# Two attentions and a routed feed-forward: constants loaded earlier, one-hots on three engines, two queues reordered

**Profiler page.** One profiled execution on the slowest core, in us unless ns is written; L12 is line 12 of the kernel. 1 busy time (PEld: TensorE's weight loads), 2 busy tenths in 40 slices (PEclk: granted clock), 3 DMA queues, 4 the chain that ended last, 5 costly groups with the idle time before them and its releaser, 6 DMA issues. The chain is left out here.

```text
span 1649.1 us, 38251 instructions
## 1 busy us (share of the span) xinstructions
PE 1390.4 (84%) x12994; PEld 1156.5 (70%) x12994; DVE 1177.1 (71%) x2828; ACT 924.1 (56%) x1991; POOL 1084.7 (66%) x826
## 2 busy tenths in 40 slices
PE   2788999999968876898998988705999999999996
PEld 2566777777646654666666665505999999999996
DVE  4577887878857881999999999747555556555553
ACT  0566777777743324666666665340555555655653
POOL 4867787777624540676777767605777777777773
PEclk7899999999999997999999999958999999999998
DMA  6674758576720006264554545096777787777774
GB/s 204 141 188 128 208 153 202 162 181 195 170 82 1 0 18 148 68 133 97 120 118 103 129 100 107 14 352 237 211 209 206 213 216 207 224 208 208 222 207 112
DMA packets 115619, 255.70 MB, mean 155 GB/s; under 512 B 14880, under 2 KB 74528, under 8 KB 109280
## 3 DMA queue, kind: packets, MB, share of 16 engines
q1 hardware_dynamic: 74832, 151.32, 35.3%
q0 software_dynamic: 37440, 102.26, 23.0%
q10 hardware_dynamic: 3280, 1.25, 0.3%
HBM read 193.70 MB, written 61.08 MB: 154 GB/s over the span
## 5 line engine op out<-in xcount | busy, mean ns | idle before, releaser
L1193 POOL TENSOR_TENSOR c_pr<-c_ex,c_rden 128x1024 f32<-128x1024 f32 x128 | 253.5, 1986 | 130.9 <-DVE c_rden L1250 130.4
L2015 PE MATMUL e_ps_y<-e_w_high,e_hT 128*128 128x256 f32 x1248 | 231.5, 285 | 12.2 <-DMA e_w_low<-weights_low,low_at 11.9
L1999 PE MATMUL e_ps_h<-e_rowsT,e_w_high 128*128 128x256 f32 x1248 | 238.6, 284 | 1.8 <-DMA e_w_low<-weights_low,low_at 1.8
L1832 ACT ACTIVATE e_h<-e_ps_h,e_b_now 128x256 f32<-128x256 f32 x312 | 129.4, 465 | 168.6 <-PE e_ps_h L1999 154.5
L333 ACT ACTIVATE a_pr<-a_masked,a_nmx 128x256 f32<-128x256 f32 x512 | 216.8, 498 | 2.9 <-DVE a_nmx L484 2.9
L1890 POOL DMA_INDIRECT e_w_low<-weights_low,low_at x156 | 161.7, 1037 | 63.2 <-issue 35.4
L1999 PEld LDWEIGHTS e_ps_h<-e_rowsT,e_w_high 128*128 128x128 f32 x1248 | 200.9, 192 | 2.3 <-issue 2.2
L2015 PEld LDWEIGHTS e_ps_y<-e_w_high,e_hT 128*128 128x128 f32 x1248 | 191.0, 189 | 15.9 <-issue 15.6
L484 DVE CUSTOM_DVE_ANT_0 a_masked<-a_ps_s,a_mask_f 128x256 f32<-128x256 f32 x512 | 186.3, 421 | 7.7 <-PE a_ps_s L648 4.2
L1936 DVE TENSOR_TENSOR e_hT<-e_h,e_hT 128x512 fp32r<-128x512 f32 x156 | 108.1, 693 | 112.2 <-ACT e_hT L1840 111.5
L1231 DVE TENSOR_REDUCE c_mxb<-c_ps_s 128x64 bf16<-128x1024 f32 x128 | 153.0, 1196 | 47.2 <-PE c_ps_s L1355 44.4
(11 more groups left out here) (229 smaller groups left out, 3138.1 us busy)
## 6 DMA issues: line engine op xcount, KB each, us to landing
a_w_whole<-in_w SPq DMA_DIRECT2D x16, 1024.0 KB, 7.5
weights_low<-a_w_low SPq DMA_DIRECT2D x16, 1024.0 KB, 5.5
w<-in_w SPq DMA_DIRECT2D x8, 2048.0 KB, 23.0
a_k_stacked<-k_parts SPq DMA_DIRECT2D x96, 128.0 KB, 11.0
c_k_stacked<-k_parts SPq DMA_DIRECT2D x96, 128.0 KB, 4.4
k_parts<-a_k_parts SPq DMA_DIRECT2D x16, 384.0 KB, 2.6
q_parts<-a_q_parts SPq DMA_DIRECT2D x16, 384.0 KB, 2.4
a_q_stacked<-q_parts SPq DMA_DIRECT2D x16, 384.0 KB, 9.3
```

Source lines behind the costliest of these rows:

```text
L1193: pool.tensor_tensor(pr[:, i, :, qs].rearrange("p h q -> p q h"), ex[:, i % 2, qs, :], rden[:, (2 * i + u) % DENS, :].unsqueeze(2).to_broa ...
L1832: last = act.activation(h[:, p % 2, i, :], ps_h[:, f, :], ACT.Relu, bias=b1[:, f:f + 1])
L1999: last = pe.matmul(ps_h[:, f, :], w1_pair((w_high, w_low)[a], p)[:, c, P * (f % 2):P * (f % 2 + 1)], rowsT[b][:, c, :], start=c == 0 and ( ...
L2015: last = pe.matmul(ps_y[:, t, :], hT[a][:, p % 2, i, P * t:P * (t + 1)], w2_pair((w_high, w_low)[b], p)[:, i, :], start=p == 0 and t == 0 ...
```

**Old kernel.**

| what | us |
|---|---|
| time, median of 3 runs (lowest to highest) | 1645.33 (1644.15 to 1646.8) |
| the profiled execution's own time | 1651.09 |
| its span in the profile | 1649.1 |
| busy: PE / DVE / POOL / ACT | 1390.4 / 1177.1 / 1084.7 / 924.1 |
| first attention, loads of the whole weights, issue to landing (median) | 7.4 |
| second attention, ACT loads the exp table | 648.6 to 649.9 |
| second attention, last logits copied by ACT | 1074.89 |
| route, first and last constant issued by ACT | 1076.25 and 1080.83 |
| route, ACT's first 16 rows normalized | 1083.57 to 1091.54 |
| route, one-hot loop, first VectorE operation to last | 1110.34 to 1140.38 |
| route, VectorE per chunk (0.8 + 1.2 + 1.83), GpSimd per chunk | 3.6 and 2.1 |
| experts, first gather issued by GpSimd | 1145.18 |

**Reference program.**

```python
# x [16,256,256], ctx [16,256,256], 16 heads of 16, 8 experts, 2 chosen per token
x = x + xattn0(layernorm(x), ctx, ctx, mask)     # softmax over keys, masked
x = x + channel_mix(layernorm(x))
x = x + xattn1(layernorm(x), ctx, ctx)           # softmax over the heads
xn = layernorm(x)
logits = xn @ router_w + router_b
scores, idx = top_k(logits, 2)
gates = softmax(scores)
for e in range(8):                               # dense form of the experts
    h = relu(xn @ W1[e] + b1[e])
    y = h @ W2[e] + b2[e]
    out += y * combine[e]                        # gate of e, 0 where not chosen
return x + out
```

**Change tried.** In the first attention SyncE's order within a batch becomes: context load, store and load of the expert weights, writes of the query and key parts, stacked reads. In the second attention ScalarE issues the loads of the nine constants after its third batch of rows; at the stage's end the Sqrt table is loaded, and the last value product and its copy move behind the logits of the last row tile but one. In `route` the constants are there already; the product with token numbers moves from VectorE to GpSimd, and the product with gates from GpSimd to ScalarE, as eight activations per chunk. The constants' buffers and their dictionary are created in `network`.

```diff
@@ -277,13 +277,13 @@
 
             def keep_stacks(b, par, more):
 
-                q.write(sp, b, par)
-                k.write(sp, b, par)
-                store_w(b - 2)
-                load_w(b - 1)
                 if more:
                     sp.wait_ge(v_ready, b)
                     load(b + 1, 1 - par)
+                store_w(b - 2)
+                load_w(b - 1)
+                q.write(sp, b, par)
+                k.write(sp, b, par)
                 sp.wait_ge(s_ps, 2 * U * (b - 1))
                 q.stack(sp, b, par)
                 k.stack(sp, b, par)
...
@@ -984,6 +984,7 @@
         e_ready, den_ready, rden_ready = sem("e_ready"), sem("den_ready"), sem("rden_ready")
         pr_ready, pv_done = sem("pr_ready"), sem("pv_done")
         oT_ready, y_ps, x_ready, mv_kept = sem("oT_ready"), sem("y_ps"), sem("x_ready"), sem("mv_kept")
+        constants_in = sem("constants_in")
         wr_in, wr_mean, wr_ready = sem("wr_in"), sem("wr_mean"), sem("wr_ready")
         row_ready, t_ps, xT_ready, l_ps, lg_ready = sem("row_ready"), sem("t_ps"), sem("xT_ready"), sem("l_ps"), sem("lg_ready")
         v_biased, x_biased = sem("v_biased"), sem("x_biased")
...
@@ -1113,6 +1114,8 @@
                 if b == 0:
                     step_v(0, 0)
             normalize(2)
+            for n, buf in kit.constants.items():
+                act.dma_start(buf[:, :], d[n]).then_inc(constants_in, 16)
 
             def take_parts(b, par, j):
                 k.take_part(act, b, par, j, k_ps, ps_k, bk)
...
@@ -1158,11 +1161,14 @@
 
             batches(act, body)
             take_logits(2 * B - 3)
-            take_o(2 * B - 1)
+            act.preload_act_table_set("sqrt_and_others")
             for j in (2 * B - 2, 2 * B - 1):
                 copy_row(j)
                 take_xT(j)
                 take_logits(j)
+                if j == 2 * B - 2:
+                    take_o(2 * B - 1)
+            act.wait_ge(constants_in, 16 * len(kit.constants))
 
         @block.gpsimd
         def _(pool):
...
@@ -1481,9 +1487,9 @@
             values(B - 1, 2, 1)
             pe.wait_ge(x_ready, 6 * B - 5)
             step_y(2 * B - 2)
-            values(B - 1, 3, 1)
             turn_row(2 * B - 2)
             logits(2 * B - 2)
+            values(B - 1, 3, 1)
             pe.wait_ge(x_ready, 6 * B - 2)
             step_y(2 * B - 1)
             turn_row(2 * B - 1)
...
@@ -1504,10 +1510,7 @@
         def sem(name):
             return ctx.enter_context(nc.semaphore("r_" + name))
 
-        br = sb("br", [P, E])
-        order = sb("order", [P, E])
-        tile_no = sb("tile_no", [P, SLOT_TILES])
-        before = sb("before", [P, P])
+        br, order, tile_no, before, lane_no, column_no, token_no, spare_no, part_no = kit.constants.values()
         before_b, ones_b = sb("before_b", [P, P], BF16), sb("ones_b", [P, P], BF16)
         ones = sb("ones", [P, NT])
         rstd, shift = sb("rstd", [P, 2, NT]), sb("shift", [P, 2, NT])
...
@@ -1524,28 +1527,24 @@
         slot_f, slot_i = sb("slot_f", [P, 2, NT]), sb("slot_i", [P, 2, NT], I32)
         column, lane = sb("column", [P, 2, NT]), sb("lane", [P, 2, NT])
         gate = sb("gate", [P, 2, NT])
-        lane_no, column_no = sb("lane_no", [P, P]), sb("column_no", [P, COLS])
-        token_no, spare_no = sb("token_no", [P, NT]), sb("spare_no", [P, COLS])
         at_lane, at_column = [sb(f"at_lane{i}", [P, CHUNK, P])[:, :, :] for i in range(2)], sb("at_column", [P, 2, 2, CHUNK, COLS])
         in_column = sb("in_column", [P, 2, CHUNK, COLS])
         spent = low[:, :, :].rearrange("p t e -> p (t e)")
         empty, token_f = spent[:, 0:COLS], spent[:, P:P + COLS]
         past = at_column[:, 0, 0, 0:E // RT, :].rearrange("p k c -> p (k c)").rearrange("p (t e) -> p t e", e=E)
         past_n = sb("past_n", [P, SLOT_TILES])
-        part_no, low_at = sb("part_no", [P, W_PARTS]), sb("low_at", [P, SLOT_TILES, W_PARTS])
+        low_at = sb("low_at", [P, SLOT_TILES, W_PARTS])
         ps_r = ctx.enter_context(nc.psum_tensor("r_ps_r", [P, NT * E], F32))
         ps_n = ctx.enter_context(nc.psum_tensor("r_ps_n", [P, NT * E], F32))
         ps_i = ctx.enter_context(nc.psum_tensor("r_ps_i", [P, 512], F32))
 
-        pick_in, misc_in = sem("pick_in"), sem("misc_in")
         setup, sd_ready = sem("setup"), sem("sd_ready")
         shift_ready, xn_kept, lg_ready = sem("shift_ready"), sem("xn_kept"), sem("lg_ready")
         pick = sem("pick")
         ex_ready, taken_ready, counts_ps, place = sem("ex_ready"), sem("taken_ready"), sem("counts_ps"), sem("place")
         stored = sem("stored")
         one_hots, one_hots_used, inverted = sem("one_hots"), sem("one_hots_used"), sem("inverted")
-        columns_ready, gates_ready = sem("columns_ready"), sem("gates_ready")
-        MISC = 16 * 7
+        columns_ready, gates_ready, tokens_ready = sem("columns_ready"), sem("gates_ready"), sem("tokens_ready")
         block = ctx.enter_context(nc.Block())
 
         @block.sync
...
@@ -1565,11 +1564,6 @@
 
         @block.scalar
         def _(act):
-            for buf, n in ((br, "br"), (order, "order")):
-                act.dma_start(buf[:, :], d[n]).then_inc(pick_in, 16)
-            for buf, n in ((before, "before"), (tile_no, "tile_no"), (lane_no, "lane_no"), (column_no, "column_no"),
-                           (token_no, "token_no"), (spare_no, "spare_no"), (part_no, "part_no")):
-                act.dma_start(buf[:, :], d[n]).then_inc(misc_in, 16)
             act.wait_ge(setup, 1)
             act.activation(rstd[:, 1, :], rstd[:, 0, :], ACT.Sqrt).then_inc(sd_ready, 1)
 
...
@@ -1583,6 +1577,15 @@
             act.wait_ge(pick, 8)
             act.activation(ex[:, :], first_at[:, :], ACT.Exp).then_inc(ex_ready, 1)
             normalize(range(NT // 2, NT))
+            act.wait_ge(pick, 11)
+            for c in range(N_CHUNKS):
+                if c >= 2:
+                    act.wait_ge(one_hots_used, c - 1)
+                act.wait_ge(columns_ready, c + 1)
+                for k in range(CHUNK):
+                    i, t = divmod(CHUNK * c + k, NT)
+                    last = act.activation(at_column[:, c % 2, 1, k, :], in_column[:, c % 2, k, :], ACT.Copy, scale=gate[:, i, t:t + 1])
+                last.then_inc(gates_ready, 1)
 
         @block.vector
         def _(dve):
...
@@ -1597,10 +1600,8 @@
             dve.tensor_tensor(shift[:, 1, :], shift[:, 0, :], rstd[:, 0, :], ALU.mult).then_inc(shift_ready, 1)
             dve.tensor_tensor(lg[:, :, :], lg[:, :, :], rstd[:, 0, :].unsqueeze(2).to_broadcast([P, NT, E]), ALU.mult)\
                 .then_inc(lg_ready, 1)
-            dve.wait_ge(pick_in, 32)
             dve.wait_ge(lg_ready, 1)
             dve.tensor_tensor(lg[:, :, :], lg[:, :, :], br[:, :].unsqueeze(1).to_broadcast([P, NT, E]), ALU.add).then_inc(lg_ready, 1)
-            dve.wait_ge(misc_in, MISC)
             dve.tensor_copy(before_b[:, :], before[:, :]).then_inc(setup, 1)
             dve.wait_ge(lg_ready, 2)
 
...
@@ -1695,19 +1696,17 @@
             dve.wait_ge(pick, 11)
 
             for c in range(N_CHUNKS):
-                at, t0 = slice(CHUNK * c, CHUNK * (c + 1)), CHUNK * c % NT
+                at = slice(CHUNK * c, CHUNK * (c + 1))
                 lanes = [P, CHUNK, P]
                 if c >= 2:
                     dve.wait_ge(one_hots_used, c - 1)
                     dve.wait_ge(gates_ready, c - 1)
+                    dve.wait_ge(tokens_ready, c - 1)
                 dve.tensor_tensor(in_column[:, c % 2, :, :], column_no[:, :].unsqueeze(1).to_broadcast([P, CHUNK, COLS]),
                                   column[:, :, :].rearrange("p i t -> p (i t)")[:, at].unsqueeze(2).to_broadcast([P, CHUNK, COLS]),
                                   ALU.is_equal).then_inc(columns_ready, 1)
                 dve.tensor_tensor(at_lane[c % 2], lane_no[:, :].unsqueeze(1).to_broadcast(lanes),
-                                  lane[:, :, :].rearrange("p i t -> p (i t)")[:, at].unsqueeze(2).to_broadcast(lanes), ALU.is_equal)
-                dve.wait_ge(columns_ready, c + 1)
-                dve.tensor_tensor(at_column[:, c % 2, 0, :, :], in_column[:, c % 2, :, :],
-                                  token_no[:, t0:t0 + CHUNK].unsqueeze(2).to_broadcast([P, CHUNK, COLS]), ALU.mult)\
+                                  lane[:, :, :].rearrange("p i t -> p (i t)")[:, at].unsqueeze(2).to_broadcast(lanes), ALU.is_equal)\
                     .then_inc(one_hots, 1)
 
             dve.wait_ge(one_hots_used, N_CHUNKS)
...
@@ -1725,15 +1724,14 @@
 
         @block.gpsimd
         def _(pool):
-            pool.wait_ge(pick, 11)
             for c in range(N_CHUNKS):
-                at = slice(CHUNK * c, CHUNK * (c + 1))
+                t0 = CHUNK * c % NT
                 if c >= 2:
                     pool.wait_ge(one_hots_used, c - 1)
                 pool.wait_ge(columns_ready, c + 1)
```

(14 more changed lines are left out.)

**Effect.** New time over old: 0.9771, so faster.

The changed kernel takes 1607.43 us (1605.61 to 1609.0, four runs) against 1646.07 us in the runs beside it: ratio 0.9771, 95% interval 0.9755 to 0.9787. The forecast was 1620 us, so the gain is 38.6 us instead of 25.3. The profiled pair is a little further apart: spans of 1649.1 and 1607.1 us.

| stage | span before | span after | difference |
|---|---|---|---|
| first attention | 487.34 | 456.54 | -30.8 |
| channel mix | 127.10 | 127.22 | +0.1 |
| second attention | 461.81 | 461.59 | -0.2 |
| route, to the first gather | 68.93 | 59.45 | -9.5 |
| experts | 503.92 | 502.30 | -1.6 |

A forecast was written before the change was run, and what follows sets the result against it. It took TensorE's context wait to bound first attention, ScalarE's issues beyond slack second attention, and DMA transfers route: 1645.3 - 14 + 2 - 12 = 1621 us, rounded to 1620, 8 in 10 between 1610 and 1633.

The forecast's parts named there:

- GpSimd's 5.10 us are off the path; what counts is TensorE's wait for the context, 1.27 us a batch, -14 us in all: First attention: GpSimd's wait for the whole weights costs nothing; removing TensorE's context wait over 11 batches gives -14 us.
- 1.27 us a batch: First attention: the TensorE wait for the context counted as saved in each of 11 batches.
- the 1 us of the rounding: First attention: 1621 us rounded down to 1620 because some startup waits should shrink too.
- the transfers end the stage, the chain's 18 us shrink to about 11: Route: the chain alone would end 18 us earlier, but transfers bound the stage; -12 us, including 1 us of the tail.
- ScalarE's nine issues, +2 us: Second attention: nine more DMA issues before the first exponential take 5.0 us, less 2.6 of slack; +2 us kept.
- The tail, -1 us: End of the second attention: the new order loses one wait of TensorE, -1 us, counted within route's -12.

**Why the prediction was wrong: right direction, the first attention sized at half.**

The kernel went from 1646.07 to 1607.43 us, where 1620 us (1610 to 1633) had been forecast. **Main cause:** in the first attention SyncE issued the load of the expert weights only behind GpSimd's last key part, and GpSimd did not split queries and keys before those weights had landed and been split. SyncE's and GpSimd's timelines of the kernel before show it:

```profile
298.87 0.39 SPq L254 DMA_DIRECT2D a_w_whole<-in_w  x1
...
325.17 0.38 SPq L254 DMA_DIRECT2D a_w_whole<-in_w  x1
```

```profile
306.26 3.74 POOL L397 TENSOR_TENSOR a_w_high<-a_w_whole,a_zeros 128x1024 fp32r<-128x1024 f32 x2 [5.10 <-DMA a_w_whole<-in_w]
310.15 4.70 POOL L403 TENSOR_TENSOR a_w_low<-a_w_whole,a_w_high 128x1024 fp32r<-128x1024 f32 x2
...
322.88 1.16 POOL L117 TENSOR_TENSOR a_k_parts<-a_k_rest,a_k_parts 128x512 bf16<-128x512 f32 x1
```

That closed a loop of 26.4 us per batch: load (7.4 us), two splits of the weights (3.8 and 4.7), query and key splits (4.6 each), 1.2 us in which SyncE issues the key parts' write and the weights' store, and round again. Moving SyncE's weight store and load ahead of the part writes, and nothing else, took 25.5 us off (1618.97 against 1644.44 us). The full new SyncE order took 27.8 off (1616.62 us).

- **"GpSimd's 5.10 us are off the path; what counts is TensorE's wait for the context, 1.27 us a batch, -14 us in all": the step that failed.** GpSimd's wait was the path. With the context load alone moved forward, TensorE's wait for it vanished, a wait for GpSimd's rows of 1.7 us took its place, and the kernel was not faster (1648.9 against 1644.44 us, ratio 1.0028). TensorE's short wait was only the place where the loop showed. The stage gained 30.8 us in the profiles and 27.8 us with the new SyncE order alone, not 14.
- **"1.27 us a batch": two thirds of what a steady batch gave.** The gain there was 2.0 us each (211 to 195 us for eight). The rows of TensorE's weight loads add up to it: 12.5 us for the context and 3.7 for GpSimd's rows in eight batches. The matmul rows showed 10.2 and 1.3, and TensorE's busy time fell by 4.3 us when the waits went.
- **Three early batches got only the 1 us of the rounding, "for some startup waits".** There the loop was longer (28.8, 28.1 and 30.4 us between weight loads), TensorE waited 1.6, 3.0 and 4.2 us for the context, and after the two long waits the key product took 3.61 and 3.50 us instead of 1.89. The granted clock was 1.00 until 118.57 us, where the first of these products began, then 0.56 and 0.50, and 1.00 again from 122.2. The fifth V product came 12.7 us earlier after the change. The Trainium skill, "TensorE: Matmul & The Clock Gate", section "The HAM clock gate", says that the throttled clock is the default and activity releases it; this trace agrees: 1.89 us in a busy stretch, 3.61 and 3.50 after an idle one.
- **Route: "the transfers end the stage, the chain's 18 us shrink to about 11": the mechanism held, the gain was 1.5 us smaller.** The token list came 18.2 us earlier in the stage, the first gather 9.5. With the one-hot loop back on two engines the list came 4.8 us later and the kernel took 1607.59 us, the same. With 2 MB more of stores it took 1614.4 us. What the forecast left out is the time from the last byte to the gather: the transfers ended near 1102 us and the gather was issued at 1104.80, 2.8 us later, while before it followed the list by 1.5 us. The Trainium skill, "DMA: Bandwidth & Descriptors", section "Bandwidth", gives 425 GB/s for a 16 MB load on a core alone. Here the stage's mixed loads and stores ran somewhat below it, at 385 to 413 GB/s, with a share of 1.02 to 1.09 (1055 to 1100 us).
- **ScalarE's nine issues, +2 us: measured +0.4.** They began while the last rows were still being normalized, so the exponential's table load came 3.0 us later, not 5.0, and 2.64 us of that were slack.
- **The tail, -1 us: +1.05 us in the profiled pair, and the sign hangs on the clock.** The second attention's last stretch took 14.85 us before and 15.90 after. With the old order put back it took 14.64, and the kernel 1606.79 us, the same within the spread. But the same new order took 13.27 us in the run with 2 MB more of stores, in which the first output product of the stretch ran at full clock (1.13 us instead of 2.07). So the order gave 1.6 us in the one run where the clock stayed full at the stretch's start, and cost 1.3 where it fell there. Why it falls there in some runs and not in others is open.

The terms as measured: SyncE's order -27.8, everything else together -9.0 (1607.59 against 1616.62 us, with the one-hot loop still on two engines); the profiles put -9.5 in route. The experts' -1.6 us and the second attention's first part, 1.3 us shorter, lie in code that the change leaves alone but for the nine issues, and were not traced further.

**What to carry to other kernels.**

When an engine that looks off the path waits for a transfer whose issue waits for that same engine, add up the loop: if it comes to the distance between iterations, it sets the pace, and the short waits elsewhere only show where it surfaces. Read what a removed wait gives from the distance between iterations against the busy engine's own need, and read TensorE's waits from its weight loads too; look at the first iterations by themselves. Where transfers fill a stage at full rate, a faster compute chain there buys nothing beyond the moment the last byte lands. And judge the order of a short stretch at the same granted clock on both sides: here the clock turned a gain of 1.6 us into a loss of 1.3.

**What the runs showed of the hardware that was not expected.**

- After waits of 3.0 and 4.2 us of TensorE in a stretch otherwise busy, eight 128x256 products took 3.61 and 3.50 us instead of 1.89. The granted clock still read 1.00 during the wait of 3.0 us and fell to 0.56 only with the work behind it. After a wait of 1.6 us the product took 1.99 us at a clock of 1.00, and the clock stayed at 1.00 over the waits of 1.3 us in the steady batches.
- The clock did not fall at the same place in every run of the same code. At the end of the second attention, after the same wait of 1.67 us, the first output product took 2.07 and 2.08 us in two runs with the new order and 1.13 in a third; with the old order it took 1.13 in three and 2.07 and 2.08 in two.
- After the transfer-bound stage the next stage's first gather was issued some 2.8 us after the DMA engines fell idle (share 0.93 in 1100 to 1102, 0.06 after it, gather at 1104.80). With 2 MB more of stores it was some 3 us (share 1.04 until 1105, 0.09 in 1105 to 1107, gather at 1108.35).
- ScalarE issued DMAs while its earlier activations were still running: the first of nine at 615.5 us, the last rows normalized until near 617.4.
